# A table of step orders for each round of a three-stage software pipeline

**Trace summary.** The page is one execution under the profiler, slowest core; times in us unless marked ns, Lnnn a source line. Parts: engine busy times, 40 slices in busy tenths (PEclk is TensorE's granted clock), DMA queues, the critical chain, the costliest instruction groups (busy, mean ns, idle before and its releaser), DMA issues.

```text
span 784.5 us, 10629 instructions
## 1 busy us (share of the span) xinstructions
PE 636.0 (81%) x3840; PEld 446.6 (57%) x3840; DVE 494.0 (63%) x1656; ACT 232.1 (30%) x559; POOL 190.9 (24%) x231
## 2 busy tenths in 40 slices
PE   5444797877598799988887899986878999768995
PEld 2222454545475666666655666664757667558773
DVE  0446446784845756868767467859664446976374
ACT  2212723126432332243323431253223201125200
POOL 0421113310331413103323322104232310523111
PEclk9555878999568999999899899999978999999998
DMA  5100001000001000000000000000000000000000
GB/s 189 39 0 1 0 1 40 1 1 0 0 1 40 1 1 1 2 0 21 1 20 1 1 1 1 1 2 20 0 21 1 1 1 1 21 0 21 0 17 23
DMA packets 8115, 9.75 MB, mean 12 GB/s; under 512 B 288, under 2 KB 6272, under 8 KB 8064
## 3 DMA queue, kind: packets, MB, share of 16 engines
q1 hardware_dynamic: 8064, 9.08, 3.7%
HBM read 6.02 MB, written 3.06 MB: 12 GB/s over the span
## 4 chain that ended last, share of the span: by engine, by line
PE 52%; DVE 31%; issue 7%; ACT 5%; POOL 3%; DMA 1%; POOLq 0%; SPq 0%; ACTq 0%; DVEq 0%
PE PS L601 5%; DVE ntm L968 5%; PE PS L753 4%; PE PS L755 3%; PE PS L730 3%; PE PS L754 3%; PE PS L628 3%; PE PS L623 3%; DVE sm L1070 3%; PE PS L707 3%; PE PS L453 3%; PE PS L471 2%; DVE st L953 2%; DVE kept L1260 2%; PE PS L448 2%
## 5 line engine op out<-in xcount | busy, mean ns | idle before, releaser
L753 PE MATMUL PS<-w_hi,h_hi 128*125 128x512 f32 x192 | 86.9, 453 | 32.4 <-DVE acc L1260 32.3
L707 PE MATMUL PS<-f_hi,w_hi 128*128 128x250 f32 x192 | 64.3, 335 | 30.5 <-DVE h_exp L1232 14.0
L1070 DVE TENSOR_TENSOR sm<-PS,weights 125x500 f32<-125x500 f32 x96 | 60.3, 669 | 45.5 <-PE PS L601 45.2
L755 PE MATMUL PS<-w_hi,h_lo 128*125 128x512 f32 x192 | 78.6, 409 | 0.0
L754 PE MATMUL PS<-w_lo,h_hi 128*125 128x512 f32 x192 | 78.1, 407 | 0.0
L1260 DVE SCALAR_TENSOR_TENSOR kept<-PS,comb,kept 125x128 f32<-125x128 f32 x192 | 65.6, 342 | 11.4 <-PE PS L755 11.4
L707 PEld LDWEIGHTS PS<-f_hi,w_hi 128*128 128x128 f32 x192 | 39.5, 206 | 52.5 <-issue 19.5
L753 PEld LDWEIGHTS PS<-w_hi,h_hi 128*125 128x125 f32 x192 | 36.4, 190 | 56.0 <-DVE acc L1260 48.0
L379 POOL TENSOR_TENSOR q_own<-q,weights 128x500 f32<-128x500 f32 x48 | 48.9, 1030 | 74.6 <-PE PS L601 66.2
L909 ACT ACTIVATE sil<-PS 128x250 f32<-128x250 f32 x96 | 36.4, 379 | 92.2 <-PE PS L709 89.6
L968 DVE TENSOR_SCALAR ntm<-PS,mv,rstd 125x128 f32<-125x128 f32 x144 | 48.0, 402 | 19.8 <-POOL rstd L356 19.8
(11 more groups left out here) (147 smaller groups left out, 1333.5 us busy)
## 6 DMA issues: line engine op xcount, KB each, us to landing
x<-x_cm SPq DMA_DIRECT2D x8, 375.0 KB, 3.7
out<-kept SPq DMA_DIRECT2D x8, 312.5 KB
kept<-wsplit SPq DMA_DIRECT2D x4, 384.0 KB, 8.0
weights<-wpack SPq DMA_DIRECT2D x1, 884.0 KB, 6.9
out<-kept SPq DMA_DIRECT2D x8, 61.5 KB
weights<-wpack SPq DMA_DIRECT2D x1, 456.0 KB, 3.6
```

The costliest lines, as they stand in the source:

```text
L707: mm(dst, part(name, 0, col, col + D), f_hi[s][:, cs], start=True, stop=False)
L753: mm(dst, hi, part("expert_out", 0, col, col + BANK), start=hh == 0, stop=False)
L755: last = mm(dst, lo, part("expert_out", 0, col, col + BANK), start=False, stop=hh == 1)
L1070: V.tensor_tensor(sm[s][0:TOK, QH * half:QH * (half + 1), :], src, causal, ALU.mult).then_inc(S["masked"], 1)
```

**Timings so far.**

| what | value |
|---|---|
| median of 3 runs | 780.81 us (780.5 to 789.29) |
| the profiled execution's own time | 786.32 us |
| its span in the profile | 784.5 us |
| TensorE (PE) matmul busy | 636.0 us, 81% |
| VectorE (DVE) busy | 494.0 us, 63% |
| ScalarE (ACT) busy | 232.1 us, 30% |
| GpSimd (POOL) busy | 190.9 us, 24% |
| chain that ended last | PE 52%, DVE 31%, issue 7%, ACT 5%, POOL 3% |

**Reference program.**

```python
# 1. token block: three convolutions, two layer norms, a feed-forward part, a max over 3 positions
h = silu(conv1(xt)); h = silu(conv3(h)); h = conv1(h)
y = layer_norm(h + x); ff = gelu(y @ w1.T) @ w2.T
y = layer_norm(ff + y); h = max_pool(y, 3)                     # (8, 748, 128)
# 2. linear attention with decay, 8 heads of 16
q, k, v = split(layer_norm(h) @ qkv_w.T)                       # q, k through elu + 1
log_cum = cumsum(log(0.9 + 0.1 * sigmoid(x @ decay_w.T)))
num = einsum(q * exp(log_cum), cumsum(k * exp(-log_cum) (x) v)) # causal
h = h + rms_norm((num / den) @ out_w.T) * norm_scale
# 3. mixture of experts: one shared expert, 2 groups of 4 experts, best 2 of the chosen group
f = layer_norm(h)
out = h + shared(f) + sum_e comb[:, e] * (swiglu(f @ expert_in.T) @ expert_out[e].T)
```

**Change tried.** The common list is replaced by one string for each round, which says which stage takes its next step. A stage's own steps keep their order. Rounds 2 and 3 have the same string; in rounds 0 and 5, with one stage each, the order is what it was.

```diff
-def merged(**stages):
-    row = [((at + 0.5) / len(steps), stage, name) for stage, steps in stages.items() for at, name in enumerate(steps)]
-    return [(stage, name) for _, stage, name in sorted(row)]
-
-def order():
-    conv, norms, heads = a_steps()
-    attention, tail = b_steps()
-    first = attention.index("s4")
-    units = [f"c{n}" for n in range(BACK)]
-    second = HIDDEN_UNITS + SHARED_UNITS + 6
-    return (merged(A=conv, B=attention[:first], C=units[:HIDDEN_UNITS])
-            + merged(A=norms, B=attention[first:], C=units[HIDDEN_UNITS:second])
-            + merged(A=heads, B=tail, C=units[second:]))
-
-ORDER = order()
+ORDERS = [
+    "A" * 38,
+    ("ABAABABABBBABAABABBABABABABABBABBABABBBABBAABBBBAABBBBAAABBBABABAABABABBAAAAABAA"),
+    ("CCACCCACCABCABBBBCBACBBCABBACCBCABBCCABCBCBCACCACCACBABCACCCAACABBCAACACAACBBCABBBCCCCBBBACABCCBCBBA"
+     "BBCBACCBACBACAACACCBCBBACBBACCAACCAA"),
+    ("CCACCCACCABCABBBBCBACBBCABBACCBCABBCCABCBCBCACCACCACBABCACCCAACABBCAACACAACBBCABBBCCCCBBBACABCCBCBBA"
+     "BBCBACCBACBACAACACCBCBBACBBACCAACCAA"),
+    ("BCCBCBBCBBBCBCBBCBCBCCCCCBCCCCCBBCBCBCBCCBCBCBBCCCCBCCBBCCCCCBBCBCCCCCCBCCBCBBCBBCCBCCBCCBCBCBBBCB"),
+    "C" * 56,
+]
+
+STEPS = dict(A=sum(a_steps(), []), B=sum(b_steps(), []), C=[f"c{n}" for n in range(BACK)])
 
 def walk(**stages):
     for t in range(ROUNDS):
         running = {n: stage(t - LAG[n]) for n, stage in stages.items() if 0 <= t - LAG[n] < PAIRS}
-        for n, name in ORDER:
-            if n in running:
-                done = next(running[n])
-                assert done == name, (done, name)
+        for n in ORDERS[t]:
+            name = next(running[n])
+            assert name in STEPS[n], (n, name)
```

**Predicted.** The prediction took TensorE as nearest to its limit, with VectorE bounding the late part of a round. Its gains, 4.1 + 4.1 + 9.6 = 17.8 us, taken from 780.8 gave 763 us, between 742 and 786.

**Effect.** Faster: a run takes 8.9% less time than it did.

The kernel went from 785.05 to 715.71 us (medians of four runs each, one after the other on one chip): a ratio of 0.911, with a 95% interval from 0.903 to 0.919. The prediction was 763 us. The new kernel was timed on three more chips and took 707.2, 711.6 and 712.1 us there, at ratios from 0.893 to 0.910.

A forecast was written before the change was run, and what follows sets the result against it.

The forecast's parts named there:

- The counted term: Late in rounds 2 to 4: 3, 3 and 7 expert units leave VectorE's full stretch, gaining 17.8 us.
- Rounds 2 and 3, 8.2 us counted: Rounds 2 and 3: 14 instead of 17 expert units follow B's step at0, gaining 4.1 us in each round.
- Round 1, counted as zero: Round 1, without C: A's heads follow B's residual steps, one chain waiting less, both ending later; zero gain.
- Round 4, 9.6 us counted: Round 4: 10 instead of 17 expert units of C follow B's step at0, gaining 9.6 us.
- the gain can come only from idle time: Whole kernel: no instruction is added or removed, only order changes in rounds 1 to 4; no size of its own.
- The rival that I feared: End of rounds 1 to 3: A's end runs bare, costing 34 us, kernel near 797 us; slower by over 2%: 0.16.

**Why the prediction was wrong.**

The direction was right, and the mechanism and size were wrong: 763 us was forecast with 742 as the lower end, and 715.7 measured. The main cause of the measured gain is that TensorE waits less in rounds 1 to 4 because the three stages' steps stand better in the in-order streams of all engines together, while moving VectorE's work out of the end of the rounds gave nothing by itself. TensorE's idle time in rounds 1 to 5 fell from 102.5 to 51.1 us, and as its granted clock rose from 0.891 to 0.906 over the execution, its busy time fell by 16.5 us for the same matmuls.

- **The counted term: 17.8 us from moving 3, 3 and 7 expert units out of the stretch that VectorE bounds.** This is the step that failed. With those units moved and nothing else, the kernel took 784.4 us, a ratio of 0.998 [0.995, 1.001] to the kernel before; with all units of C at their new places in rounds 2 and 3 and stages A and B in the old order, 1.003. I had read a full VectorE (9 tenths) as a load, and a load can be moved. But the waits shrank only from 13.4 to 9.6 us in round 3, and the round by 1 us: the remaining units still stood directly behind VectorE's long residual steps, and TensorE's longest wait there, 3.6 us, was for accumulations behind one of them.
- **Rounds 2 and 3, 8.2 us counted.** With the old order put back there alone, the kernel took 758.0 us against 715.7, so they give about 42 us (39 to 53 by ratios, as the two ran on different chips). Part of it is a kind of wait that I had passed over, hidden units early in the round that wait for VectorE's products (8.8 us in round 3 before, 3.4 after). With only the front of the two rounds put back, the kernel lost 29 us, and with only the tail 45, beside 707.2 on the same chip.
- **Which part of the order does it can't be said by parts.** As ratios to the kernel before, since the chips differ: C's places alone (1.003), A against B alone (0.971), even spreading with the new shares (0.966) and A's projections set beside B's residual steps (0.958) each left rounds 2 and 3 no better, or hardly better, than with the whole old order (0.960). Only stretches in the joint order of all three stages gained.
- **Round 1, counted as zero** because "one chain waiting less for the other and both ending later" looked even. With the old order put back in round 1 the kernel took 730.6 us; with only its last part put back, 727.3; its window was 123.6 and 122.1 us then. In the old order projections of A and tail steps of B waited for each other step by step; in the new one each covers the other's waits, and the round took 106 to 110 us instead of 124.
- **Round 4, 9.6 us counted, came out at 5 to 8.** Its window shrank by 10 to 13 us, but round 5 grew by 2 to 4, and on one chip the kernel with round 4 put back took 717.1 us beside 712.1.
- **The price of idle time was left out.** I held that the gain can come only from idle time and took a microsecond of waiting as a microsecond. Where sums that nobody reads delayed VectorE in rounds 2 and 3, 13.9 us more of TensorE's idle time came with 12.2 us more of its busy time.
- **The rival that I feared**, A's end bare at the end of rounds 1 to 3 at 11.3 us each, didn't come: the new kernel's rounds 1 to 3 have 14, 6 and 9 us of idle time in all.

That the waits arise in the queues is read from single waits in the traces, and every run with a part of the old order put back brought waits back; the size of a loss couldn't be foretold that way. With the tail of rounds 2 and 3 put back 740 us were expected and 753 measured, and halving the waits on accumulations alone, by A's projections beside B's residual steps, gained nothing that the time shows. Two further orders, chosen by replaying the streams in order, were expected at 670 to 690 us and came out at 711.0 and 715.1 beside 711.6 for the new one. Open: which neighbours in the string matter most, and what holds the last 6 to 10 us of idle time in each of rounds 2 to 4. Giving one engine another order than the rest wasn't tried.

**What to carry to other kernels.**

Where several stages share in-order engines, look at each wait for the instruction that stands ahead of the awaited one in the other engine's queue. That TensorE is 86% busy in a round and another engine full in a part of it doesn't bound the gain from reordering: here a table of orders gave 9% with no instruction changed. Judge an order as a whole, on the chip, since halves of a good one were worth little and some mixtures cost more than they saved. And reckon that idle time of TensorE can cost more than its length: here 13.9 us of it came with 12.2 us more busy time at a lower granted clock.

**What the runs showed of the hardware.**

TensorE's granted clock fell after short waits in round 5 of the new kernel: a hidden unit waited 2.24 us, further ones 0.16 and 0.31 us, and then the clock was granted at half, 0.50, for 6.5 us (its lower level, 1.2 GHz of 2.4), and it was back at 1.00 after that. The windows of the new kernel (columns as above), and under them matmuls of one shape before, within and after that stretch:

```profile
633.60:638.90 5.30, 3.03 (x24) 2.86 (x24) 3.12 (x7) 2.43 (x5) 2.20 (x3) 1.00 0.14 33
638.90:641.30 2.40, 1.92 (x13) 1.52 (x13) 2.33 (x8) 0.84 (x4) 0.00 (x0) 0.93 0.30 82
641.30:647.80 6.50, 5.90 (x24) 5.31 (x25) 6.03 (x17) 2.40 (x7) 1.94 (x3) 0.50 0.02 4
647.80:652.00 4.20, 4.20 (x37) 4.20 (x37) 2.08 (x5) 3.17 (x9) 2.06 (x4) 1.00 0.00 0
...
639.14 0.28 PE L705 MATMUL PS<-f_lo,w_hi 128*128 128x250 f32 x1
641.67 0.42 PE L705 MATMUL PS<-f_lo,w_hi 128*128 128x250 f32 x1
648.04 0.27 PE L705 MATMUL PS<-f_lo,w_hi 128*128 128x250 f32 x1
```

Round 2 has the same 961 or so matmuls in every kernel, and in its windows more idle time goes with a lower granted clock, with small exceptions:

| order of round 2 | idle us | busy us | granted clock |
|---|---|---|---|
| new | 6.2 | 142.4 | 0.98 |
| new, front put back | 14.6 | 148.3 | 0.96 |
| common, A's projections beside B's residuals | 20.0 | 150.0 | 0.95 |
| new, tail put back | 20.2 | 151.6 | 0.94 |
| common (kernel before) | 21.9 | 151.6 | 0.94 |
| common, only units moved | 22.4 | 152.1 | 0.93 |
| A against B new, C's places common | 23.6 | 153.0 | 0.92 |
| common, the other rounds new | 24.2 | 151.9 | 0.94 |
| C's places new, A against B common | 27.0 | 156.0 | 0.91 |

From the first row to the fifth 15.7 us of idle time go with 9.2 us of busy time. The length of the idle time alone doesn't set the clock, though. In round 3, of nearly the same matmuls, the kernel before had 24.8 us of idle time at 0.96, and the new order with its front put back 18.2 at 0.98. Round 1 of the new order, with 14 to 15 us of idle time in each of six traces, had 88.5 to 95.6 us of busy time at 0.91 to 0.84. The Trainium skill's page "TensorE: Matmul & The Clock Gate" describes in "A second HAM failure mode: psum-queue depth-cycling" that short idle moments of TensorE between groups of matmuls make the clock go back and forth; the rows of round 2 agree, and the run with the added sums shows more of both with the order kept.
